# A lookup-and-interaction tower: a tenth table is looked up by matmul in three blocks, features lie 27 numbers a sample, and the tail's order is changed

## The chip, the cores and the metric

The kernel runs on one core of a Trainium2 chip, as one launch. The metric is its device time in microseconds (us). Three runs of the kernel before took 373.8 us in the median (373.67 to 376.69). One more execution was taken with the profiler; it took 375.89 us.

## What is computed

For each of 2048 samples, 26 rows of 128 numbers are looked up in 26 tables (of 1000 to 125,000 rows), by the sample's 26 IDs. With the sample's dense features they make 27 vectors; all 351 dot products of two different ones are formed. The dense features, the products and the dense features again (607 numbers) go through three layers:

```
e = stack([tbl_f[ids[:, f]] for f in range(26)], axis=1)        # 2048 x 26 x 128
x = concat(dense[:, None, :], e)                                # 2048 x 27 x 128
flat = einsum('bfd,bgd->bfg', x, x)[:, iu, ju]                  # 351 pairs, f < g
h = concat(dense, flat, dense)
h = relu(h @ W_top1 + b_top1)       # 607 x 512
h = relu(h @ W_top2 + b_top2)       # 512 x 256
y = h @ W_top3                      # 256 x 1
```

## The kernel before, in words

**Tiles and blocks.** The samples are cut into 16 tiles of 128 (t), and two tiles make one of 8 blocks (b). A tile's features stand in one of four parts of `feats`, a slot for each of the 27 vectors of each sample, the vector's 128 numbers along the partitions. They lie by twos: sample 2i at 59 i, sample 2i+1 at 59 i + 32, with a gap of five zeros between the two (`TWO`, `W`).

**Two ways to look up.** (1) GpSimd gathers rows from a table in memory (L352), 128 rows for one table and one tile, four tables to a chunk, six chunks in flight (`rows`); TensorE transposes them (`turn_rows`, L619), and ScalarE evicts them into `feats` (`empty_turn`, L379). 18 gathers are made for each of the tiles 0 and 1, 17 for each later one, 274 in all. (2) Eight small tables stay on the chip, each split into a rounded part and a rest (`round_table` on ScalarE, L365, `second_part` on VectorE, L510). VectorE compares the wanted IDs with row numbers (`one_hot`, L504, eight or ten instructions for one lookup, two buffers), and TensorE multiplies both parts with these one-hots (`look_up`, L608: 16 or 20 matmuls for the 256 samples of a block); ScalarE evicts the result (L372). A ninth table, of 1250 rows, is gathered in block 0 and looked up so in the seven blocks after it. In block 0 four tables are multiplied unsplit (L603).

**What is done with a tile.** `products` (L639) runs 128 small matmuls for each half of a tile, each of one sample's 27 columns with themselves; ScalarE evicts them to one of two buffers `diag` (L396), and VectorE turns them and picks the pairs (`make_table`, L518 to L528). TensorE turns the pairs (L648), ScalarE copies them (`copy_pairs`, L415), and then come the first layer (L659, L661; evicted at L402), the second (L670; L409) and the third (L678).

**The order.** Each engine's program is written out by hand and waits on semaphores. A tile t has four segments s. On TensorE: s = 0 products(t, 0); s = 1 products(t, 1); and in each segment some chunks of tile t+1 (the last two in s = 3) and one lookup of the next block (`LOOK_AT`: in an even tile tables 0 to 3, in an odd one 4 to 7; the ninth behind table 4). After that come, in s = 1, the second layer of tile t-1, in s = 2 its third layer and the turn of the pairs of t, and in s = 3 the first layer of t. VectorE makes the one-hots of one lookup ahead, and `make_table(t)` in s = 1. Tiles 14 and 15 have no lookups. Tile 15 has a tail of its own: both products, the second layer of tile 14, the dense matmuls (L727), the turn of pairs, the layers (L733, L740, L746).

**SP's queue.** SP loads the nine tables, the dense weights, the first IDs and the small weights, W2 among them; it then waits until the ninth table is split, because the table lies where the pair weights (`w_pairs`) go, and loads these. After that it loads IDs (`load_wanted`), dense features and stores results, tile by tile. VectorE waits for all these weights in tile 0 before it goes on.

Of the kernel before, what the change touches and what calls it, by code (L numbers as in the profile page):

```python
# [5 lines left out]
F32 = mybir.dt.float32  # L6
# [16 lines left out]
SMALL = (10, 13, 17, 19, 21, 23, 24, 25, 22)  # L23
SMALL_ROWS = (1000,) * 7 + (1250,) * 2
LARGE = tuple(f for f in range(N_TABLES) if f not in SMALL) + SMALL[-1:]
# [5 lines left out]
NS = NT - 1  # L31
# [4 lines left out]
LOOK_AT = ((0,), (1,), (2,), (3,), (4, NS), (5,), (6,), (7,))  # L36


def tables_of(b):

    return tuple(k for ks in LOOK_AT for k in ks if k < NS or b > 0)

# [16 lines left out]

W = P // GS  # L60
TWO = W + SLOTS
TWOS = P // 2
FT = TWOS * TWO + 8
# [24 lines left out]
DENSE = 4  # L88
# [7 lines left out]

def gathers_of(t, k):

    return CHUNK[k][1] - (k == NC - 1 and t >= JT)
# [34 lines left out]
def tower_program(nc, gather_ids, small_ids, dense_cols, dense_rows, small_tables, large_tables,  # L134
                  w_pairs, w_dense, w_dense2, w2, w3, b1, b2, y):
    ctx = ExitStack()
    with ctx:  # L137
# [18 lines left out]
        diag = [sb(f"diag{i}", [P, GROUPS * SLOTS]) for i in range(2)]  # L156
# [32 lines left out]
        w_in = sem("w_in")  # L189
        w1_ready = sem("w1_ready")  # L190
# [32 lines left out]
        def samples_at(at, some):  # L223

            return bass.AP(tensor=feats[:, :].tensor, offset=at, ap=[[FEAT_TILES * FT, P]] + some + [[TWO, TWOS], [W, 2]])

        def slots_of(t, w, m):

            return samples_at(t % FEAT_TILES * FT + w, [[1, m]])

        def slot_of_pair(v):
            k = LOOKS[v][1]
            return samples_at(LOOKS[v][0] % 2 * JT * FT + (1 + k if k < NS else SLOTS - 1), [[FT, JT]])

        def wanted_first(v):

            if v < WANTED:
                return wanted[v][0:CP, :].bitcast(F32)
            if v == NS - 1:
                return pairs[0:CP, 0:BS]  # L240
            return diag[1][0:CP, (v - WANTED) * BS:(v - WANTED + 1) * BS]

        def raw_table(k):

            if k == NS:
                return w1_sb[0:CP, 0:CH[k] * D]
            if k == NS - 1:
                return table[0:CP, 0:CH[k] * D]
            return feats[0:CP, 2 * FT + k * CH[k] * D:2 * FT + (k + 1) * CH[k] * D]

        def part_of(part, k):
            return part[:, CH_AT[k] * D:(CH_AT[k] + CH[k]) * D]
# [27 lines left out]
        def _(sp):  # L280
# [7 lines left out]
            def load_table(k):  # L288
                src = small_tables[k].rearrange("(p c) d -> p (c d)", c=CH[k])
                for a, b in ((0, 112), (112, CP)):  # L290
                    sp.dma_start(raw_table(k)[a:b, :], src[a:b, :]).then_inc(raw_in[k], 16)
# [11 lines left out]
            for k in range(NT):  # L303
# [53 lines left out]
        def _(act):  # L357
# [5 lines left out]
            def round_table(k):  # L363
                act.wait_ge(raw_in[k], 32)
                nc.scalar.activation(part_of(table_hi, k), raw_table(k), ACT.Copy).then_inc(hi_ready[k], 1)  # L365

            def empty_lookup(v):
                act.wait_ge(look_full, v + 1)
                if v == NS:
                    for k in range(NS):  # L370
                        act.wait_ge(lo_ready[k], 1)
                nc.scalar.activation(slot_of_pair(v),  # L372
                                     look_bank(v)[:, 0:BS].rearrange("d (j b x) -> d j b x", j=JT, x=2), ACT.Copy)\
                    .then_inc(side_read, 1)

            def empty_turn(t, k):
# [3 lines left out]
                                     turn_bank(q)[:, 0:m * P].rearrange("d (f b x) -> d f b x", f=m, x=2), ACT.Copy)\  # L380
                    .then_inc(side_read, 1)

            def place_dense(t):
                act.wait_ge(dense_in[t % DENSE], 16 * (t // DENSE + 1))
                by_sample = bass.AP(tensor=feats[:, :].tensor, offset=t % FEAT_TILES * FT,
                                    ap=[[FEAT_TILES * FT, P], [2 * TWO, GROUPS], [TWO, 2], [W, 2]])
                nc.scalar.activation(by_sample, dense[t % DENSE][:, :].rearrange("d (h j n) -> d n h j", h=2, j=2),
                                     ACT.Copy)\
# [406 lines left out]
```

## Time and profile before

| | |
|---|---|
| median of three runs | 373.8 us |
| the profiled execution | 375.89 us, of it the span from the first to the last instruction 374.1 us |
| mean granted clock of TensorE | 0.991 of full speed |
| TensorE busy (matmuls) | 351.4 us, 94% of the span |
| GpSimd busy | 263.7 us, 70% |
| VectorE busy | 245.2 us, 66% |
| ScalarE busy | 191.2 us, 51% |

In the rows below, PE is TensorE (PEld its weight loads, which overlap the matmuls), DVE is VectorE, ACT ScalarE, POOL GpSimd and SP SyncE. Busy time is an average over stages with different limits, and issuing time between two gathers is not counted as busy; so the shares alone don't say which engine ends last. "issue" is time in which an engine waited for nothing that the profile shows. A row of the timeline merges neighbouring instructions of one form.

### The profile page before, as it was taken

To read this page: it belongs to the slowest core of one execution; us is meant where nothing else is said; L and a number is where in the kernel's file an instruction comes from. 1 tells how busy PE (TensorE), PEld (TensorE's weight loads), DVE (VectorE), ACT (ScalarE), POOL (GpSimd) and SP (SyncE) were. 2 spreads that over 40 slices of the span, in tenths; PEclk is the share of its full clock that TensorE was granted. 3 is DMA by queue.
4 is the path that set the end of the run, shared out by engine and by line. 5 is a ranking of instruction groups with operands and counts; after the bars stand their busy time and mean duration, and the time that the engine had idled before them with its cause. 6 is when DMAs were issued, how large, how long until landed. Compare 5 with 4: busy or idle time off the path is not lost.

```text
span 374.1 us, 14756 instructions
## 1 busy us (share of the span) xinstructions
PE 351.4 (94%) x6474; PEld 331.4 (89%) x6474; DVE 245.2 (66%) x671; ACT 191.2 (51%) x343; POOL 263.7 (70%) x282
## 2 busy tenths in 40 slices
PE   8998879999999999998999999999999999998777
PEld 7887769989999999998989999999989999997676
DVE  5899994947668484965749394884849485741121
ACT  3476733646446374545547364455546364554322
POOL 6777777777777777777777777777777777777200
PEclk9999999999999999999999999999999999999889
DMA  8996364442334444333433424333434523222100
GB/s 174 262 253 196 81 177 91 84 103 71 82 91 85 89 79 93 81 96 77 86 77 90 97 66 107 81 92 73 87 80 85 101 75 87 53 57 53 30 4 0
DMA packets 25333, 35.02 MB, mean 94 GB/s; under 512 B 8506, under 2 KB 19154, under 8 KB 25270
## 3 DMA queue, kind: packets, MB, share of 16 engines
q0 software_dynamic: 8768, 17.97, 20.5%
q1 hardware_dynamic: 14422, 15.96, 18.1%
q8 instruction: 51, 0.84, 0.9%
q10 hardware_dynamic: 2080, 0.15, 0.5%
q14 instruction: 12, 0.10, 0.1%
HBM read 34.05 MB, written 0.01 MB: 91 GB/s over the span
## 4 chain that ended last, share of the span: by engine, by line
PE 60%; POOL 26%; issue 10%; DMA 2%; POOLq 0%; ACT 0%; DVE 0%
POOL rows L352 26%; PE side L608 24%; PE prod L639 10%; PE mlp L659 8%; PE side L619 6%; PE mlp L670 6%; PE mlp L661 3%; DMA rows<-in_tbl,ids 1%; PE mlp L678 1%; PE side L648 1%; PE prod L733 1%; DMA ids<-in_gather_ids 1%; PE side L740 0%; POOLq L137 0%; PE prod L727 0%
## 5 line engine op out<-in xcount | busy, mean ns | idle before, releaser
L352 POOL DMA_INDIRECT rows<-in_tbl,ids x274 | 262.9, 959 | 84.5 <-issue 80.8
L504 DVE TENSOR_SCALAR onehot<-wanted,row_no 125x256 fp32r<-125x256 int32 (+1 forms) x564 | 177.1, 386 | 86.4 <-PE side L608 82.8
L608 PE MATMUL side<-onehot,table_hi 125*128 125x256 f32 x566 | 142.8, 291 | 3.6 <-DVE onehot L504 1.5
L608 PE MATMUL side<-onehot,table_lo 125*128 125x256 f32 x566 | 137.8, 282 | 0.0
L608 PEld LDWEIGHTS side<-onehot,table_hi 125*128 125x128 f32 x566 | 107.8, 190 | 7.1 <-issue 7.1
L608 PEld LDWEIGHTS side<-onehot,table_lo 125*128 125x128 f32 x566 | 108.2, 191 | 0.0
L379 ACT ACTIVATE feats<-side 128x512 f32<-128x512 f32 (+2 forms) x80 | 79.3, 1031 | 3.5 <-PE side L619 2.8
L372 ACT ACTIVATE feats<-side 128x256 f32<-128x256 f32 x71 | 46.8, 659 | 62.8 <-PE side L608 52.4
L639 PE MATMUL prod<-feats 128*27 128x27 f32 (+1 forms) x4096 | 54.4, 193 | 9.2 <-issue 4.6
L639 PEld LDWEIGHTS prod<-feats 128*27 128x27 f32 (+1 forms) x4096 | 44.7, 104 | 18.5 <-issue 11.0
L518 DVE STREAM_TRANSPOSE table<-diag 128x864 f32<-128x864 f32 x16 | 32.1, 2004 | 30.1 <-ACT diag L396 30.0
L659 PE MATMUL mlp<-pairs_t,w_sb 117*128 117x128 f32 x360 | 51.3, 280 | 0.0
L619 PE MATMUL side<-ident,rows 128*128 128x128 f32 x274 | 43.0, 280 | 3.9 <-DMA rows<-in_tbl,ids 3.7
L659 PEld LDWEIGHTS mlp<-pairs_t,w_sb 117*128 117x128 f32 x360 | 46.4, 196 | 0.0
L402 ACT ACTIVATE h<-mlp,b_sb 128x128 f32<-128x128 f32 x60 | 17.1, 367 | 45.6 <-PE mlp L661 45.6
L619 PEld LDWEIGHTS side<-ident,rows 128*128 128x128 f32 x274 | 30.6, 141 | 7.4 <-DMA rows<-in_tbl,ids 4.8
L396 ACT ACTIVATE diag<-prod 128x432 f32<-128x432 f32 x32 | 17.1, 533 | 37.9 <-PE prod L639 37.8
L670 PE MATMUL mlp<-h,w_sb 128*128 128x128 f32 x240 | 30.9, 284 | 0.0
L670 PEld LDWEIGHTS mlp<-h,w_sb 128*128 128x128 f32 x240 | 29.5, 200 | 0.0
L661 PE MATMUL mlp<-dense,w_sb 128*128 128x128 f32 x120 | 23.5, 277 | 0.0
L661 PEld LDWEIGHTS mlp<-dense,w_sb 128*128 128x128 f32 x120 | 18.6, 195 | 0.0
L409 ACT ACTIVATE h<-mlp,b_sb 128x128 f32<-128x128 f32 x30 | 9.4, 363 | 18.0 <-PE mlp L670 18.0
(54 smaller groups left out, 161.5 us busy)
## 6 DMA issues: line engine op xcount, KB each, us to landing
wanted<-in_small_ids SPq DMA_DIRECT2D x63, 128.0 KB
rows<-in_tbl,ids POOLq DMA_INDIRECT x274
feats<-in_tbl SPq DMA_DIRECT2D x7, 448.0 KB
dense<-in_dense_rows SPq DMA_DIRECT2D x16, 64.0 KB, 3.5
w_sb<-in_w_pairs SPq DMA_DIRECT2D x1, 702.0 KB
table<-in_tbl SPq DMA_DIRECT2D x1, 560.0 KB
w_sb<-in_tbl SPq DMA_DIRECT2D x1, 560.0 KB
w_sb<-in_w SPq DMA_DIRECT2D x1, 512.0 KB
```

Source lines behind the costliest of these rows:

```text
L352: gp.indirect_dma_start(rows[:, q % SLOTS_OF_ROWS, f * D:(f + 1) * D], None, large_tables[g + f], bass.IndirectOffsetOnAxis(ap=ids[:, t, g ...
L372: nc.scalar.activation(slot_of_pair(v), look_bank(v)[:, 0:BS].rearrange("d (j b x) -> d j b x", j=JT, x=2), ACT.Copy)\
L379: nc.scalar.activation(slots_of(t, 1 + NS + g, m), turn_bank(q)[:, 0:m * P].rearrange("d (f b x) -> d f b x", f=m, x=2), ACT.Copy)\
L396: nc.scalar.activation(diag[t % 2][:, r * PART_COLS:(r + 1) * PART_COLS], prod[n % PRODS][:, 0:PART_COLS], ACT.Copy).then_inc(prod_read, 1)
L504: made = nc.vector.tensor_scalar(onehot[v % 2][:, c - row_nos_at(h), :], wants, row_no[:, c:c + 1], None, ALU.is_equal)
L518: nc.vector.transpose(by_row[:, :, 0:SLOTS].rearrange("p i j -> p j i"), diag[t % 2][:, :].rearrange("p (n j) -> p j n", j=SLOTS)).then_in ...
L608: last = nc.tensor.matmul(look_bank(v)[:, 0:BS], part_of(part, k)[:, c * D:(c + 1) * D], onehot[v % 2][:, c, :], start=(c == 0 and part is ...
L619: last = nc.tensor.transpose(turn_bank(q)[:, f * P:(f + 1) * P], rows[:, q % SLOTS_OF_ROWS, f * D:(f + 1) * D], ident[:, :])
L639: last = nc.tensor.matmul(prod[m % PRODS][i * W:i * W + own, g * SLOTS:(g + 1) * SLOTS], feats[:, at:at + own], feats[:, at:at + SLOTS], s ...
L659: nc.tensor.matmul(mlp[:, n * P:(n + 1) * P], w1_sb[0:PR, c * H1 + n * P:c * H1 + (n + 1) * P], pairs_t[:, c * P:(c + 1) * P], start=(c == ...
L661: last = nc.tensor.matmul(mlp[:, n * P:(n + 1) * P], w1_sb[:, PC * H1 + n * P:PC * H1 + (n + 1) * P], dense[t % DENSE][:, :], start=False, ...
L670: last = nc.tensor.matmul(mlp[:, n * P:(n + 1) * P], w2_sb[:, c * H2 + n * P:c * H2 + (n + 1) * P], h1[:, c * P:(c + 1) * P], start=(c == ...
```

## The change

Four things are done. (1) A tenth table (20, of 1250 rows) is looked up by one-hot matmuls in blocks 3, 5 and 7, in the segment of table 6, behind it; in the other blocks it is gathered as before. Its raw rows are loaded into the place of W2 and, for the last 256 columns, into `h2`, once seven lookups are done and table 6 is split; they are split in tile 0, and only then is W2 loaded. Six gathers go. (2) A sample's 27 features now lie next to each other, without the gap. (3) There is one `diag` instead of two, and three dense buffers instead of four. (4) In the tail, the second layer of tile 14 stands between the two parts of the products of tile 15, on TensorE and on ScalarE.

```diff
-LOOK_AT = ((0,), (1,), (2,), (3,), (4, NS), (5,), (6,), (7,))
+LOOK_AT = ((0,), (1,), (2,), (3,), (4, NINTH), (5,), (6, TENTH), (7,))
+TENTH_IN = (3, 5, 7)
...
-TWO = W + SLOTS
-TWOS = P // 2
-FT = TWOS * TWO + 8
+FT = P * SLOTS + 8
...
-DENSE = 4
+DENSE = 3
...
-    return CHUNK[k][1] - (k == NC - 1 and t >= JT)
+    return CHUNK[k][1] - (k == NC - 1 and t >= JT) - (k == NC - 2 and t // JT in TENTH_IN)
...
-        diag = [sb(f"diag{i}", [P, GROUPS * SLOTS]) for i in range(2)]
+        diag = sb("diag", [P, GROUPS * SLOTS])
...
         def slots_of(t, w, m):
-            return samples_at(t % FEAT_TILES * FT + w, [[1, m]])
+            at = t % FEAT_TILES * FT
+            return feats[:, at:at + P * SLOTS].rearrange("d (b w) -> d w b", w=SLOTS)[:, w:w + m, :]
...
         def raw_table(k):
+            n = CH[k] * D
+            if k == TENTH:
+                return (w2_sb[0:CP, :], 0, N1 * H2), (h2[0:CP, 0:n - N1 * H2], N1 * H2, n)
...
+            if k == NS - 2:
+                return (w2_sb[0:CP, 0:n], 0, n),
... SP
-            for k in range(NT):
+            for k in range(TENTH):
                 load_table(k)
...
-            sp.dma_start(w2_sb[:, :].rearrange("p (c n) -> p c n", c=N1),
-                         w2.rearrange("(c p) n -> p c n", c=N1)).then_inc(w_in, 16)
...
-            sp.wait_ge(lo_ready[NS], 1)
+            sp.wait_ge(first_ids_ready, 1)
+            sp.wait_ge(look_full, NS - 1)
+            sp.wait_ge(lo_ready[NS - 2], 1)
+            load_table(TENTH)
+            sp.wait_ge(lo_ready[NINTH], 1)
             sp.dma_start(w1_sb[0:PR, 0:PC * H1].rearrange("p (c n) -> p c n", c=PC),
...
+                    if t == 0 and s == 2:
+                        sp.wait_ge(lo_ready[TENTH], 1)
+                        sp.dma_start(w2_sb[:, :].rearrange("p (c n) -> p c n", c=N1),
+                                     w2.rearrange("(c p) n -> p c n", c=N1)).then_inc(w2_in, 16)
... ScalarE
-                if r == 0 and t >= 2:
-                    act.wait_ge(table_made, t - 1)
+                if r == 0 and t >= 1:
+                    act.wait_ge(table_made, t)
...
+                    if t == 0 and s == 2:
+                        round_table(TENTH)
                     if s == PAIRS_AT:
...
             read_products(LAST, 0)
+            finish_second_layer(LAST - 1)
             read_products(LAST, 1)
-            finish_second_layer(LAST - 1)
... VectorE
-                nc.vector.memset(between, 0.0).then_inc(pads_ready, 1)
-                nc.vector.memset(feats[:, i * FT + TWOS * TWO:(i + 1) * FT], 0.0).then_inc(pads_ready, 1)
+                nc.vector.memset(feats[:, i * FT + P * SLOTS:(i + 1) * FT], 0.0).then_inc(pads_ready, 1)
...
+                    if t == 0 and s == 3:
+                        second_part(TENTH)
... TensorE
-                        at = t % FEAT_TILES * FT + n // 2 * TWO + n % 2 * W
+                        at = t % FEAT_TILES * FT + n * SLOTS
...
                     if s == 1 and t >= 1:
+                        if t == 1:
+                            pe.wait_ge(w2_in, 16)
                         second_layer(t - 1)
...
             products(LAST, 0)
+            second_layer(LAST - 1)
             products(LAST, 1)
-            second_layer(LAST - 1)
```

## Rows read from the trace of the kernel before

**Rows 1.** The page's first part: busy us, share of the span, instructions.

```profile
PE 351.4 (94%) x6474; PEld 331.4 (89%) x6474; DVE 245.2 (66%) x671; ACT 191.2 (51%) x343; POOL 263.7 (70%) x282
```

**Rows 2.** The chain of waits, in order of time: start us, us, what.

```profile
264.16 0.94 POOL rows L352
...
348.13 2.48 DMA rows<-in_tbl,ids
```

**Rows 3.** The waits from 53 to 340: us in total, times, longest us.

```profile
DVE onehot L504 <- PE side L608: 82.8, 32, 5.5
POOL rows L352 <- issue: 67.7, 222, 0.3
...
PEld prod L639 <- issue: 7.0, 34, 0.4
```

**Rows 4.** The gathers' line: duration ns min/median/max, first and last start.

```profile
L352 POOL DMA_INDIRECT rows<-in_tbl,ids x274: 940/944/2021, 2.9 to 348.1; - x137
```

**Rows 5.** The timeline of TensorE at the end: start us, us, instructions, [idle before].

```profile
349.45 0.66 PE L619 MATMUL side<-ident,rows 128*128 128x128 f32 x4 [1.33 <-DMA rows<-in_tbl,ids]
350.65 0.47 PE L619 MATMUL side<-ident,rows 128*128 128x128 f32 x1 [0.55 <-DMA rows<-in_tbl,ids]
350.92 1.49 PE L659 MATMUL mlp<-pairs_t,w_sb 117*128 117x128 f32 x6
...
356.08 2.25 PE L639 MATMUL prod<-feats 128*27 128x27 f32 x242
360.41 0.30 PE L639 MATMUL prod<-feats 128*27 128x27 f32 x14 [2.08 <-issue]
360.64 3.60 PE L670 MATMUL mlp<-h,w_sb 128*128 128x128 f32 x16
...
365.05 0.49 PE L648 MATMUL side<-ident,pairs 128*117 128x128 f32 x3
```

**Rows 6.** Stretches at the end: us, busy by engine, granted clock, DMA share, GB/s.

```profile
347.20:350.60 3.40, 1.58 (x11) 1.15 (x11) 0.21 (x1) 1.85 (x4) 1.57 (x2) 1.00 0.23 58
350.60:354.10 3.50, 3.45 (x17) 3.45 (x18) 0.00 (x0) 0.97 (x2) 0.00 (x0) 0.51 0.02 5
...
360.80:364.20 3.40, 3.40 (x17) 3.40 (x18) 2.68 (x3) 0.51 (x1) 0.00 (x0) 0.51 0.02 5
```

**Rows 7.** The chain of waits, two lookups in tile 1.

```profile
60.94 4.31 PE side L608 x36
```

**Rows 8.** The timeline of TensorE around the end of tile 13.

```profile
331.78 0.71 PE L619 MATMUL side<-ident,rows 128*128 128x128 f32 x5
...
335.08 0.83 PE L659 MATMUL mlp<-pairs_t,w_sb 117*128 117x128 f32 x6
...
338.75 1.83 PE L639 MATMUL prod<-feats 128*27 128x27 f32 x128
```

**Rows 9.** The timelines of VectorE and TensorE in tile 5.

```profile
156.72 5.69 DVE L504 TENSOR_SCALAR onehot<-wanted,row_no 125x256 fp32r<-125x256 int32 x18
...
159.22 0.61 PE L678 MATMUL mlp<-h,w_sb 128*128 128x128 f32 x4
```

**Rows 10.** The timelines of VectorE and TensorE in tile 0.

```profile
44.67 2.07 DVE L504 TENSOR_SCALAR onehot<-wanted,row_no 125x256 fp32r<-125x256 int32 x7
...
50.00 8.04 DVE L504 TENSOR_SCALAR onehot<-wanted,row_no 125x256 fp32r<-125x256 int32 x26
...
47.00 0.36 PE L608 MATMUL side<-onehot,table_hi 125*128 125x256 f32 x1 [1.45 <-DVE onehot L504]
...
52.57 0.44 PE L619 MATMUL side<-ident,rows 128*128 128x128 f32 x2 [0.93 <-DMA rows<-in_tbl,ids]
```

**Rows 11.** A stretch in which the pair weights arrive: columns as in Rows 6.

```profile
46.00:48.00 2.00, 1.00 (x8) 1.03 (x9) 2.00 (x4) 0.70 (x1) 1.55 (x2) 1.00 0.92 337
```

**Rows 12.** The timelines of ScalarE and VectorE in the tail.

```profile
356.19 1.14 ACT L402 ACTIVATE h<-mlp,b_sb 128x128 f32<-128x128 f32 x4 [4.62 <-PE mlp L661]
...
363.57 0.52 DVE L528 COPY pairs<-table 128x351 f32<-128x351 f32 x1
```

**Rows 13.** The page's DMA queues: packets, MB, share of 16 engines.

```profile
q8 instruction: 51, 0.84, 0.9%
```

More of the change, by code:

```diff
@@ L21 @@
 N_TABLES = 26
-SMALL = (10, 13, 17, 19, 21, 23, 24, 25, 22)
-SMALL_ROWS = (1000,) * 7 + (1250,) * 2
-LARGE = tuple(f for f in range(N_TABLES) if f not in SMALL) + SMALL[-1:]
+SMALL = (10, 13, 17, 19, 21, 23, 24, 25, 22, 20)
+SMALL_ROWS = (1000,) * 7 + (1250,) * 3
+OTHERS = tuple(f for f in range(N_TABLES) if f not in SMALL)
+LARGE = OTHERS[:15] + SMALL[9:] + OTHERS[15:] + SMALL[8:9]
+TENTH_IN = (3, 5, 7)
 CP = 125
@@ L240, in wanted_first, with part_of @@
                 return pairs[0:CP, 0:BS]
-            return diag[1][0:CP, (v - WANTED) * BS:(v - WANTED + 1) * BS]
+            return diag[0:CP, (v - WANTED) * BS:(v - WANTED + 1) * BS]
         def raw_table(k):
-            if k == NS:
-                return w1_sb[0:CP, 0:CH[k] * D]
-            if k == NS - 1:
[L248 to L252, printed above, removed]
+            n = CH[k] * D
+            if k == TENTH:
+                return (w2_sb[0:CP, :], 0, N1 * H2), (h2[0:CP, 0:n - N1 * H2], N1 * H2, n)
+            if k == NINTH:
+                return (w1_sb[0:CP, 0:n], 0, n),
+            if k == NS - 1:
+                return (table[0:CP, 0:n], 0, n),
+            if k == NS - 2:
+                return (w2_sb[0:CP, 0:n], 0, n),
+            return (feats[0:CP, 2 * FT + k * n:2 * FT + (k + 1) * n], 0, n),
+        def part_of(part, k, a=0, b=None):
+            return part[:, CH_AT[k] * D + a:CH_AT[k] * D + (CH[k] * D if b is None else b)]
         def row_nos_at(h):
@@ L289, in load_table @@
                 src = small_tables[k].rearrange("(p c) d -> p (c d)", c=CH[k])
-                for a, b in ((0, 112), (112, CP)):
-                    sp.dma_start(raw_table(k)[a:b, :], src[a:b, :]).then_inc(raw_in[k], 16)
+                for place, x, z in raw_table(k):
+                    for a, b in ((0, 112), (112, CP)):
+                        sp.dma_start(place[a:b, :], src[a:b, x:z]).then_inc(raw_in[k], 16)
             def load_dense(t):
@@ L363, in round_table @@
             def round_table(k):
-                act.wait_ge(raw_in[k], 32)
-                nc.scalar.activation(part_of(table_hi, k), raw_table(k), ACT.Copy).then_inc(hi_ready[k], 1)
+                act.wait_ge(raw_in[k], 32 * len(raw_table(k)))
+                for place, a, b in raw_table(k):
+                    last = nc.scalar.activation(part_of(table_hi, k, a, b), place, ACT.Copy)
+                last.then_inc(hi_ready[k], 1)
             def empty_lookup(v):
@@ L384, in place_dense @@
                 act.wait_ge(dense_in[t % DENSE], 16 * (t // DENSE + 1))
[L385 to L388, printed above, removed]
+                nc.scalar.activation(slots_of(t, 0, 1)[:, 0, :].rearrange("d (n s) -> d n s", s=GS),
+                                     dense[t % DENSE][:, :].rearrange("d (s n) -> d n s", s=GS), ACT.Copy)\
                     .then_inc(dense_placed, 1)
@@ L509, in second_part @@
                 dve.wait_ge(hi_ready[k], 1)
-                nc.vector.tensor_tensor(part_of(table_lo, k), raw_table(k), part_of(table_hi, k).bitcast(F32),
-                                        ALU.subtract).then_inc(lo_ready[k], 1)
+                for place, a, b in raw_table(k):
+                    last = nc.vector.tensor_tensor(part_of(table_lo, k, a, b), place,
+                                                   part_of(table_hi, k, a, b).bitcast(F32), ALU.subtract)
+                last.then_inc(lo_ready[k], 1)
             def make_table(t):
@@ L602, in look_up @@
                     for c in range(CH[k]):
-                        last = nc.tensor.matmul(look_bank(v)[:, 0:BS], raw_table(k)[:, c * D:(c + 1) * D],
+                        last = nc.tensor.matmul(look_bank(v)[:, 0:BS], raw[:, c * D:(c + 1) * D],
                                                 onehot[v % 2][:, c, :].bitcast(F32), start=(c == 0), stop=(c == CH[k] - 1))
```

45 lines of the change are left out of this document (24 added, 21 removed).

## The prediction, made before the change was run

> **What bounds the kernel now.** I read the page first: TensorE is busy for 94% of the span, far ahead of the others [rows 1]. The chain of waits says something else: from 264 us to the last look-up it runs through GpSimd's gathers, one after another (68 of them), and then through the landing of the last one [rows 2]. So two engines claim the end. The waits between 53 and 340 us decide it: in this stretch GpSimd has only its 0.3 us of issue per gather, and TensorE waits for no gather at all; what it loses there are short stops in the products, 7.0 us in 34 of them [rows 3]. Both therefore run free side by side. GpSimd's 274 gathers go from 2.9 to 348.1 us, one each (348.1 - 2.9) / 273 = 1.26 us [rows 4], and TensorE's own work paces the tiles. They meet only in tile 14, which has no lookups: there TensorE runs out of work and waits 1.33 and 0.55 us for the last rows, and then runs the first layer of tile 14 in 356.08 - 350.92 = 5.16 us [rows 5]. That is slow because the clock fell: in the stretch before, TensorE was busy 1.58 of 3.4 us, and the granted clock of the next one is 0.51; it falls a second time at 360.8 us, behind a gap of 2.08 us [rows 5, 6]. So the gathers cost the end 1.9 us of waiting and a slow first layer. All else is TensorE.
>
> **The change, part by part.** The sum is made against the profiled execution, 375.9 us (span 374.1); the median of the runs is 373.8, so I add the difference to that.
>
> *Three more lookups on TensorE.* 36 matmuls of this form take 4.31 us, 0.1195 each [rows 7]; 3 lookups of 20 are **+7.2**. Nothing covers them, because TensorE has no idle time for them before tile 14. Six transposes go: 0.71 us for five, 0.14 each [rows 8], **-0.8**.
>
> *Their one-hots.* The tenth table stands behind lookup 6 in an odd tile, so VectorE makes its ten one-hots right after that tile's make_table, in the place where it now makes those of lookup 7. In tile 5 that place begins at 156.72, and ten cost 10 x 5.69 / 18 = 3.16, so they end at 159.88. TensorE is through lookup 6 at 159.22 [rows 9] and now goes on with the third layer; it would stand at the new lookup instead. From VectorE's last one-hot to the first matmul on it I take the 0.26 us of tile 0, 47.00 - (44.67 + 2.07) [rows 10]. The wait is 159.88 + 0.26 - 159.22 = 0.92 us, and the pattern of an odd tile repeats: **+2.8** for three. Ends: 0, if VectorE comes earlier, and 3 x 3.16 = 9.5, if nothing overlaps. I take the rows' own offset. The one-hots of lookup 7 then end 3.4 us later, while TensorE has 2.4 us of lookup and 1.6 of small work ahead of it: no second wait.
>
> *The start.* The tenth table (640 KB, four DMAs) is queued on SP ahead of the pair weights, once table 6 is split; VectorE passes its wait for these weights by 50.00 and makes the eight one-hots of lookup 11 until 50.00 + 8/26 x 8.04 = 52.47, just in time for TensorE, which is held there by rows that let it go on at 52.57 [rows 10]. At the 337 GB/s of the weights' own burst [rows 11] 640 KB are 1.9 us, and most of it comes ahead of that burst; two feature memsets no longer stand ahead on VectorE. I take **+0.3**; ends 0 (no gain, since the rows of tile 1 hold TensorE until 52.57 in any case) and +2 (the whole transfer on the path). Behind SP's new wait for the split table in tile 0 stand the next IDs, wanted in tile 1 only; ScalarE's rounding (two instructions) stands ahead of copy_pairs of tile 0, under the same gather wait; W2 then has until the second layer in tile 1. These three I cost at nothing; without that cover they are the upper end.
>
> *GpSimd.* Six gathers of 1.26 us are 7.6 us: the last would issue at 340.6 us, while TensorE comes later than now. Its waits for rows go, **-1.9**, and with no idle stretch ahead the first layer of tile 14 runs as that of tile 13 does, 338.75 - 335.08 = 3.67 us [rows 8]: **-1.5** (ends -1.5 and 0). With gathers beside them 128 products take 1.83 us [rows 8]; without, 242 take 2.25 [rows 5], that is 1.19 for 128. Tile 14's products would run without: 0.64 for each part. A gap like the one below stands in its second part and can grow as the first shrinks, so I take one: **-0.6** (ends -1.3 and +0.5).
>
> *The tail.* Products of tile 15 start at 356.08 and end at 360.71 with the gap of 2.08 in them [rows 5]. ScalarE has the first layer's output ready 1.25 us after that start [rows 12], so the new order is 1.3 + 1.8 (second layer at full clock, half of the 3.6 here) + 1.2 = 4.3. I read the gap as TensorE waiting for instructions: the instruction queue made 51 transfers for its 12,948 matmuls and weight loads, one per 254 [rows 13], and 512 products come here without a pause. With the second layer between them some 0.3 is left: 4.6, as now. Behind the products, the pairs are ready 364.09 - 360.71 = 3.4 us later [rows 12], but TensorE, on second layer and dense matmuls at half clock, turns them only at 365.05 [rows 5]; that 0.96 goes. On the other side TensorE now has only the 8 dense matmuls in those 3.4 us and is otherwise idle, as it was for much of 347.2 to 350.6, ahead of the first fall [rows 6]. So I let the clock fall once more, behind the products instead of in them. A fall here lasts about 3.4 us and costs up to half of that; part of it will lie under waits: +0.96. Together **0**; ends -1.0 (the clock holds) and +2.8 (gap and fall both). The Trainium skill ("Runtime: NRT & Kernel Launch", section "Instruction fetch mechanics") has instructions fetched ahead in blocks of 256, the crossing mostly hidden. The count per transfer agrees, the hiding does not: by that rule the gap is something else and need not close, a tail 1.8 us longer.
>
> *Without cost.* The features' new layout keeps all matmul shapes and both strides of the evictions far apart; ScalarE, which writes them, is busy half the time [rows 1]. One diagonal buffer and three dense buffers ask for work done a tile ago.
>
> Sum: 7.2 - 0.8 + 2.8 + 0.3 - 1.9 - 1.5 - 0.6 + 0 = **+5.5**: 381.4 for the profiled execution, **379.3 us** for the median.
>
> **The rivals.** *GpSimd decides.* The chain's last third is gathers [rows 2]; if TensorE followed them, six fewer would give 373.8 - 7.6 = 366.2. It decides if TensorE waits for rows before tile 14; against it stands that there is no such wait in 287 us [rows 3]. 0.11.
>
> *The one-hots are in time and the tail keeps its gain.* Then 5.5 - 2.8 - 1.0 = +1.7, 375.5 us. For it: VectorE is idle 82.8 us in the stretch, waiting for TensorE [rows 3]; against it, it is just not idle at that place [rows 9]. 0.20.
>
> *The start goes wrong:* table, rounding and pair weights land behind each other and lookup 11, at present in time to 0.1 us [rows 10], and first_layer(0) come 2 to 4 us late: 5.5 + 3 - 0.3 gives 382.0. 0.08.
>
> *The gap stays* wherever the second layer is put (TensorE's pause belongs to the products and not to what stands ahead of them): the tail's 4.6 is then 6.4, +1.8, 381.1. For it: nothing in the rows names what ends the gap [rows 5]; against it, the tiles with other work between the parts lose 7.0 us in 34 stops, 0.2 each [rows 3]. 0.03. The rule of "Runtime: NRT & Kernel Launch" in the Trainium skill would have it so.
>
> **The numbers.** My forecast has 0.58; its own range is 377 to 382 by the ends of the waits and the tail. A measurement of this kernel can tell about 1% from no change (370.1 to 377.5). Faster is the first rival, 0.11. Same is the second, 0.20, with 0.07 of the forecast's lower end: 0.27. Slower is the rest, 0.62. A range of 374.5 to 382.5 leaves out the first rival and the outer parts of the others.
>
> **What would show it.** TensorE with no wait for rows after 60 us; three waits of about 0.9 us for one-hots, in tiles 5, 9 and 13; first layer of tile 14 in 3.7 us at full clock; last gather well before tile 14's products; the gap in the last products under 0.5 us, the last turn of pairs right behind the pairs. Wrong: TensorE waiting for rows in the middle, a first layer of tile 0 later than 56 us, or products that change their pace with the layout.

## The result and the profile after

The changed kernel takes **388.5 us** in the median of ten runs (384.7 to 390.9), the kernel before on the same chip 374.6 us (373.5 to 377.8): a ratio of 1.034, 95% interval 1.029 to 1.039. The ratio, taken from fast executions alone, stands for 12.7 us; the two medians differ by 13.9. It is slower, as forecast, but by over twice the 5.5, and outside the range. The profiled execution took 389.47 us, its span is 387.7.

By the page's first part TensorE is busy for 360.5 us, 93% of the span, against 94% in [rows 1]; the shares don't tell where the time went. So I compare when TensorE starts the products of certain tiles, in the timeline of each kernel's trace (us). The last five kernels are experiments, told in the next section.

| kernel | tile 1 | tile 5 | tile 6 | tile 14 | tile 15 | end |
|---|---|---|---|---|---|---|
| before | 58.4 | 143.9 | 167.0 | 338.8 | 356.1 | 374.1 |
| changed | 63.0 | 150.1 | 176.0 | 354.5 | 368.7 | 387.7 |
| layout alone | 59.7 | 145.9 | 168.9 | 341.8 | 355.5 | 372.8 |
| load alone | 62.0 | 148.2 | 171.0 | 343.5 | 356.7 | 374.6 |
| lookups alone | 60.0 | 146.7 | 172.4 | 350.0 | 366.0 | 383.5 |
| changed, old tail | 60.3 | 147.4 | 173.9 | 352.8 | 367.7 | 385.9 |
| changed, no load | 58.2 | 145.1 | 171.2 | 349.5 | 362.8 | 383.4 |

From before to changed, 13.6 us are: start +4.6; tiles 1 to 4 +1.6; three stretches with a tenth lookup (tiles 5, 9, 13) +2.8, +3.1, +3.0; the tiles between them +0.6; tile 14 -3.1; tail +1.0.

*Start.* The timelines of SP, VectorE and TensorE in tile 0 of the changed kernel (start us, us, ..., [idle before]):

```profile
42.78 0.78 SPq L303 DMA_DIRECT2D w_sb<-in_tbl  x2
...
44.44 0.37 SPq L332 DMA_DIRECT2D w_sb<-in_w_pairs  x1
...
54.00 5.01 DVE L524 TENSOR_SCALAR onehot<-wanted,row_no 125x256 fp32r<-125x256 int32 x16 [4.12 <-DMA w_sb<-in_w_pairs]
...
47.66 0.80 PE L641 MATMUL side<-ident,rows 128*128 128x128 f32 x4 [2.31 <-DMA rows<-in_tbl,ids]
...
55.09 1.54 PE L641 MATMUL side<-ident,rows 128*128 128x128 f32 x6 [3.02 <-DMA rows<-in_tbl,ids]
```

TensorE's last wait for rows ends at 55.09, not at 52.57 as in [rows 10], and VectorE's one-hots of lookup 11 begin at 54.00 instead of 50.00. The first layer of tile 0 then begins at 59.33 instead of 54.76: a sign of being wrong that the prediction had named. The stretches of the changed kernel (columns as in [rows 6]) show why, and what came on top:

```profile
45.00:52.00 7.00, 4.69 (x27) 4.36 (x25) 4.80 (x10) 2.41 (x5) 5.27 (x6) 0.76 1.00 264
...
48.00:51.00 3.00, 3.00 (x16) 3.00 (x15) 1.80 (x4) 1.21 (x1) 2.39 (x3) 0.51 1.04 270
55.00:58.20 3.20, 3.11 (x13) 2.78 (x14) 3.20 (x12) 1.72 (x2) 2.39 (x3) 0.50 0.22 53
```

The DMA engines are full for 7 us; the same stretch of the kernel before reads

```profile
45.00:52.00 7.00, 3.93 (x27) 3.08 (x27) 6.93 (x18) 3.05 (x5) 5.47 (x6) 1.00 0.73 241
```

The tenth table, the pair weights and the gathers of tile 1 share these engines, so the rows land later; and behind both waits TensorE works at a granted clock of 0.51 and 0.50, the lower of its two levels (1.2 GHz).

*Middle.* The waits of the whole span:

```profile
POOL rows L370 <- PE side L641: 10.4, 10, 2.6
...
PE side L630 <- DVE onehot L524: 1.7, 3, 0.7
...
PE side L630 <- ACT pairs_t L433: 1.2, 5, 0.2
```

GpSimd now waits for TensorE to free its buffers, 10.4 us in all (2.4 in the kernel before), and its last gather issues at 348.25 us, no earlier than before (348.13), though there are six fewer. No turn of rows waits for a gather after 60 us.

*End.* The timeline of TensorE:

```profile
360.14 0.66 PE L641 MATMUL side<-ident,rows 128*128 128x128 f32 x4 [2.58 <-issue]
...
368.68 1.27 PE L661 MATMUL prod<-feats 128*27 128x27 f32 x128
369.98 2.05 PE L692 MATMUL mlp<-h,w_sb 128*128 128x128 f32 x16
371.96 1.53 PE L661 MATMUL prod<-feats 128*27 128x27 f32 x128
374.22 1.13 PE L751 MATMUL prod<-dense,w_sb 128*128 128x128 f32 x8 [0.72 <-ACT diag L414]
376.91 0.59 PE L670 MATMUL side<-ident,pairs 128*117 128x128 f32 x3 [1.56 <-DVE pairs L550]
378.07 4.56 PE L757 MATMUL prod<-pairs_t,w_sb 117*128 117x128 f32 x24 [0.58 <-ACT pairs_t L433]
```

The waits for the last rows and the gap in the last products [rows 5] are gone. But a gap of 2.58 stands behind tile 14's products (1.20 in the kernel before, inside them), and TensorE idles 0.72 and 1.56 us in the tail; the first layer of tile 15 then takes 4.56 us, at a clock of 0.51 (379.2 to 382.6 us).

### The profile page after: what moved, and what is told of

It reads as the page before. It is cut to its first block, busy times and chain, and to the rows that moved or that the text cites. A ratio compares the mean times of both kernels' runs of the same rounds, so it can differ in the third digit from the quotient of the medians.

```text
span 387.7 us, 14908 instructions
## 1 busy us (share of the span) xinstructions
PE 360.5 (93%) x6528; PEld 339.9 (88%) x6528; DVE 253.0 (65%) x699; ACT 200.0 (52%) x348; POOL 258.5 (67%) x276
## 4 chain that ended last, share of the span: by engine, by line
PE 73%; POOL 9%; DVE 7%; issue 6%; DMA 2%; ACT 2%; DVEq 0%
PE side L630 30%; PE prod L661 12%; PE mlp L681 10%; POOL rows L370 9%; PE side L641 7%; PE mlp L692 6%; DVE onehot L524 5%; PE mlp L683 3%; DVE table L540 2%; DMA rows<-in_tbl,ids 2%; PE mlp L700 2%; PE prod L757 1%; ACT pairs_t L433 1%; PE side L670 1%; ACT y_sb L439 1%
## 5 line engine op out<-in xcount | busy, mean ns | idle before, releaser
L370 POOL DMA_INDIRECT rows<-in_tbl,ids x268 | 257.6, 961 | 89.9 <-issue 78.4
L524 DVE TENSOR_SCALAR onehot<-wanted,row_no 125x256 fp32r<-125x256 int32 (+1 forms) x594 | 185.1, 384 | 95.3 <-PE side L630 86.9
L630 PE MATMUL side<-onehot,table_hi 125*128 125x256 f32 x596 | 152.8, 294 | 4.4 <-DVE onehot L524 1.7
L630 PE MATMUL side<-onehot,table_lo 125*128 125x256 f32 x596 | 147.0, 285 | 0.0
L630 PEld LDWEIGHTS side<-onehot,table_hi 125*128 125x128 f32 x596 | 115.4, 194 | 8.7 <-issue 6.6
L630 PEld LDWEIGHTS side<-onehot,table_lo 125*128 125x128 f32 x596 | 115.7, 194 | 0.0
L392 ACT ACTIVATE feats<-side 128x256 f32<-128x256 f32 x74 | 50.9, 688 | 71.3 <-PE side L630 60.5
L399 ACT ACTIVATE feats<-side 128x512 f32<-128x512 f32 (+3 forms) x80 | 82.5, 1078 | 8.3 <-PE side L641 7.7
L692 PE MATMUL mlp<-h,w_sb 128*128 128x128 f32 x240 | 29.3, 275 | 0.0
L692 PEld LDWEIGHTS mlp<-h,w_sb 128*128 128x128 f32 x240 | 28.1, 192 | 0.1
L683 PEld LDWEIGHTS mlp<-dense,w_sb 128*128 128x128 f32 x120 | 18.2, 191 | 0.0
```

The source lines that it names most:

```text
L370: gp.indirect_dma_start(rows[:, q % SLOTS_OF_ROWS, f * D:(f + 1) * D], None, large_tables[g + f], bass.IndirectOffsetOnAxis(ap=ids[:, t, g ...
L392: nc.scalar.activation(slot_of_pair(v), look_bank(v)[:, 0:BS].rearrange("d (j b) -> d j b", j=JT), ACT.Copy)\
L399: nc.scalar.activation(slots_of(t, 1 + NS + g, m), turn_bank(q)[:, 0:m * P].rearrange("d (f b) -> d f b", f=m), ACT.Copy)\
L524: made = nc.vector.tensor_scalar(onehot[v % 2][:, c - row_nos_at(h), :], wants, row_no[:, c:c + 1], None, ALU.is_equal)
L630: last = nc.tensor.matmul(look_bank(v)[:, 0:BS], part_of(part, k)[:, c * D:(c + 1) * D], onehot[v % 2][:, c, :], start=(c == 0 and part is ...
L683: last = nc.tensor.matmul(mlp[:, n * P:(n + 1) * P], w1_sb[:, PC * H1 + n * P:PC * H1 + (n + 1) * P], dense[t % DENSE][:, :], start=False, ...
```

## The experiments

Ratios are to the kernel before, timed on the same chip, with their 95% intervals; nine of the fourteen rest on four executions of the experiment, and every trace is of one. "Changed" is 1.034.

**The tail's exchange alone**, on the kernel before:

```diff
             products(LAST, 0)
-            products(LAST, 1)
             second_layer(LAST - 1)
+            products(LAST, 1)
... and the same exchange on ScalarE
```

> The kernel before with one edit: in the tail the second layer of tile 14 stands between the two parts of the products of tile 15, on TensorE and ScalarE. The trace of the changed kernel takes 19.0 us from the first product of tile 15 to the end of the span (368.68 to 387.7), that of before 18.0 (356.08 to 374.1). Theory A, the order itself costs it (the second layer is no longer under VectorE's work on the pairs, and the clock falls for the first layer of tile 15): about +1 us, 375.6, with a gap in the last products under 0.5 us and a granted clock of about 0.5 in the matmuls on the pairs. Theory B, as predicted, the gap of 2.08 us goes and pays for the rest: 0 to -1 us, 373.6 to 374.6. Theory C, the tail is slow for another reason in the changed kernel (where the clock's fall happens to lie): this run is 1 us or more faster than before.

Ratio 1.0095 (1.0059 to 1.0131). The gap in the last products is down to 0.21. Its timeline behind them:

```profile
363.71 0.99 PE L648 MATMUL side<-ident,pairs 128*117 128x128 f32 x3 [1.56 <-DVE pairs L528]
365.28 5.15 PE L733 MATMUL prod<-pairs_t,w_sb 117*128 117x128 f32 x24 [0.58 <-ACT pairs_t L415]
```

The gap closes, and the exchange costs time all the same, as by theory A but more of it: the first layer takes 5.15 us at the fallen clock (0.50 from 363.1 to 369.9 us).

**The layout alone**, W2 early (nine tables; 27 numbers a sample, one diagonal buffer, three dense buffers; table 6 read in where W2 goes, W2 loaded in tile 0 at 45.5 us):

```diff
-FT = TWOS * TWO + 8
+FT = P * SLOTS + 8
...
+                    if t == 0 and s == 2:
...
+                        sp.dma_start(w2_sb...).then_inc(w2_in, 16)
```

> The kernel before with nine tables, but with 27 numbers a sample, one diagonal buffer, three dense buffers, table 6 loaded where W2 goes, and W2 loaded in tile 0. Between tiles 1 and 5, before any lookup of the tenth table, the changed kernel falls back by another 1.5 us (4.6 to 6.1 us behind before), and its evictions take 1238 instead of 1163 ns and 688 instead of 659. Theory A, the layout costs nothing on the path and that drift has another cause: 374.6, within 1.5 us. Theory B, the layout slows products or evictions all along: with 1.5 us in four tiles, 4 to 6 us over sixteen, 379 to 381. In both, evictions longer by 30 to 75 ns.

Ratio 1.0095 (1.0061 to 1.0128), which looked like a cost of the layout; but TensorE waits here for the rows of tile 1, behind W2:

```profile
53.86 1.54 PE L617 MATMUL side<-ident,rows 128*128 128x128 f32 x6 [4.85 <-DMA rows<-in_tbl,ids]
```

**The layout alone, W2 behind the rows of tile 1** (the line "layout alone" of the table):

```diff
-                    if t == 0 and s == 2:
+                    if t == 0 and s == 3:
...
-                        sp.wait_ge(look_full, NS - 1)
+                        sp.wait_ge(turn_full, 2 * NC)
                         sp.dma_start(w2_sb...).then_inc(w2_in, 16)
```

> The kernel before with the new layout of the features, one diagonal buffer and three dense buffers, nine tables; table 6 is read in where W2 goes, and W2 comes once the rows of tile 1 are turned (in the layout run above it came before them). Theory A, the layout costs nothing and the 3.0 us of that run were W2's transfer ahead of the rows: products of tile 1 at 58.4 to 59.5 us, ratio 0.998 to 1.004. Rival B, slower evictions (1238 instead of 1163 ns for 128x512) or the one diagonal buffer hold TensorE: ratio 1.008 or more with products of tile 1 in time.

Ratio 0.9989 (0.9963 to 1.0015): the layout costs nothing, though ScalarE's 128x512 evictions take 1238 ns instead of 1163. By these two runs W2's transfer alone, ahead of the rows, costs 1%. But its run has only four executions, and the load alone, told below, starts tile 1 as late with a larger transfer there and costs 0.3%; so the 1% is not settled.

**The tenth table behind the pair weights:**

```diff
-            load_table(TENTH)
             sp.wait_ge(lo_ready[NINTH], 1)
...
+                    if t == 0 and s == 0:
+                        load_table(TENTH)
... and ScalarE rounds the table one segment later
```

> The changed kernel, but SP sends the pair weights and the next IDs first and the tenth table behind them, and ScalarE rounds it one segment later. In the changed kernel VectorE waits 4.12 us for the pair weights, until 54.0, TensorE waits 3.02 us for gathered rows, until 55.1, and products of tile 1 start 4.6 us later than before. Theory A, the order on SP's queue is the cause: VectorE's wait goes, products of tile 1 start within 1.5 us of before (58.4), and the kernel gains 3 to 4.5 us, 384 to 385.5. Theory B, the extra 640 KB delay the gathers wherever they come in: TensorE's wait for rows in tile 0 stays over 2 us, the gain is under 1.5 us, 387 or more.

Ratio 1.042 (1.038 to 1.046). VectorE's wait for the weights is gone, but TensorE waits for rows until 54.92, 4.52 us at one stretch, and starts tile 1 at 63.0 us as in the changed kernel: this transfer delays the gathers in either place (theory B).

**The tenth table and W2 behind the rows of tile 1:**

```diff
-            load_table(TENTH)
...
-                    if t == 0 and s == 2:
+                    if t == 0 and s == 3:
+                        sp.wait_ge(turn_full, 2 * NC)
+                        load_table(TENTH)
+                    if t == 1 and s == 0:
                         sp.wait_ge(lo_ready[TENTH], 1)
                         sp.dma_start(w2_sb...)
... and ScalarE and VectorE split the table in tile 1
```

> The changed kernel, but SP sends the tenth table only when TensorE has turned the last rows of tile 1, and W2 behind its split in tile 1. In the run with the table behind the pair weights VectorE's wait was gone, yet TensorE waited 4.5 us for the rows of tile 1, and in the run with the layout alone, where W2 came in at 45.5, 4.9 us. Theory B of that run, bulk on SP's queue at 43 to 50 us delays the rows of tile 1 whatever it is: without it the wait in tile 0 is under 2 us and products of tile 1 start within 1.5 us of before (58.4); 3 to 4 us less than the changed kernel, 384.5 to 385.5, if W2 is there by the second layer in tile 1. Theory C, the rows are late for another reason (the layout, the memory's place): no change.

Ratio 1.0358 (1.0323 to 1.0393). The waits for rows in tile 0 are back to 1.47 and 0.35 us, which confirms what delayed them. The clock falls there all the same (0.5 for 6.8 us from 51.0), so that tile 1 starts at 60.8; and W2 now comes too late, and the gain is lost in tile 1:

```profile
75.75 2.50 PE L691 MATMUL mlp<-h,w_sb 128*128 128x128 f32 x10 [3.86 <-DMA w_sb<-in_w]
```

**VectorE's wait for the weights moved to the tail:**

```diff
-                            dve.wait_ge(w_in, 4 * 16)
...
+            dve.wait_ge(w_in, 4 * 16)
             for n in range(1, N1, 2):
```

> The changed kernel with VectorE's wait for the pair weights moved from tile 0 to the tail, where they are long there. Theory A, the rows of tile 1 hold TensorE and VectorE's wait of 4.1 us lies beside that: the one-hots of lookup 11 are ready by 53 us, the waits for rows stay at 2 to 3 us each, products of tile 1 start at 62 to 63 us, ratio 1.034 as the changed kernel. Rival B, it is VectorE's wait that makes the start late: the 2.5 us by which its one-hots were late go, products of tile 1 at 60 us, ratio 1.027.

Ratio 1.0331 (1.0262 to 1.0401), as the changed kernel's, but tile 1 began at 59.3 us, with waits for rows of 2.15 and 1.42 us. So neither theory is borne out as it stands: the start is that of rival B, the ratio that of theory A. The runs with one block, with the tenth lookup behind table 7 and with the old tail settle it. They leave the changed kernel's start as it is, VectorE waits 1.7 to 2.3 us for the weights in their traces, and still tile 1 starts at 59.8 to 60.3 us, behind waits for rows of 3.4 to 3.6 us in all, as here (3.6). In these traces VectorE's wait is worth 1 us at most, and the 63.0 of the changed kernel's trace is a late execution: the last rows of tile 1 were turned from 52.6 us here and from 55.1 there.

**The tenth lookup behind table 7 instead of 6:**

```diff
-LOOK_AT = (..., (6, TENTH), (7,))
+LOOK_AT = (..., (6,), (7, TENTH))
```

> The changed kernel, but the tenth table is looked up behind table 7 in the last segment of an odd tile, not behind table 6 in the one before. Per block with the lookup the changed kernel loses 2.8 to 3.1 us. Theory A, 2.4 of them are matmuls and the rest the wait for one-hots made behind make_table and for the bank behind copy_pairs: without these waits 0.5 to 0.9 us less a block, 386 to 387. Theory B, VectorE is late at any place, as two lookups stand behind each other: the wait moves and nothing is gained, 388.5.

Ratio 1.0309 (1.0267 to 1.0351). The stretches of tiles 5, 9 and 13 grow by 2.2 to 2.4 us instead of 2.8 to 3.1; 20 matmuls are 2.4 [rows 7]. TensorE waits 0.4 us in all for one-hots instead of 1.7. That is theory A in the trace, 0.7 us less a block; the ratios differ by 1.1 us, inside their intervals.

**One block instead of three:**

```diff
-TENTH_IN = (3, 5, 7)
+TENTH_IN = (7,)
```

> The changed kernel, but the tenth table is looked up in block 7 alone, not in 3, 5 and 7; in the other two blocks it is gathered as before. The loads and the tail stay. Theory A, each lookup costs TensorE 2.9 us (2.4 of matmuls and 0.5 to 0.9 of waits, less 0.2 of transposes): 5.8 us less than the changed kernel, about 383 on a chip where before takes 374. Theory B, GpSimd takes over once four of the six gathers are back: then TensorE waits for rows in tile 14 again, and the gain is 3 us or less, 385.5 or more.

Ratio 1.0168 (1.0119 to 1.0216): theory A; two lookups fewer are 1.7%, 6.4 us, 3.2 each.

**The changed kernel with the old tail** (second layer behind both products again):

> The changed kernel with the tail of before (both parts of the products of tile 15, then the second layer of tile 14). The exchange alone, on the kernel before, cost 3.6 us in the median and 2.1 us in the trace (20.1 us from the first product of tile 15 to the end, against 18.0). Theory A, that cost is the order's own (TensorE idle behind the products, the clock down for the matmuls on the pairs) and is in the changed kernel too: 2 to 3.5 us less, 385 to 386.5, and a tail of 17 to 18 us. Theory B, in the changed kernel the tail is 19.0 us for the most part because of what comes ahead: under 1 us.

Ratio 1.0311 (1.0271 to 1.0352): 1.0 us under the changed kernel, between the two theories and inside the intervals. The traces are clearer: from the first product of tile 15 to the end, the eight kernels with the exchange and nothing put into its waits took 19.0 to 20.5 us (the changed one among them), the six with the old order 17.2 to 18.2.

**The exchange, with TensorE kept at work in the tail** by do-nothing matmuls, on the kernel of the first experiment:

```diff
+            stay_awake(6, tail_l2_bank(0))
             pe.wait_ge(prod_read, PARTS * TILES)
...
+            stay_awake(13, tail_l2_bank(0))
             turn_pairs(LAST)
+            stay_awake(5, tail_l2_bank(0))
```

> The kernel before with the exchanged tail, as in the run with the tail alone, and with matmuls that do nothing (24, on a bank that is free) in TensorE's waits behind the last products and around the turn of pairs. Theory A, the exchange costs time by the clock, which falls behind the products (granted 0.5 from 363.1 for 6.8 us, 5.15 us for the 24 matmuls on the pairs instead of 2.94): the clock holds, the tail is 2.2 us shorter than in the run without them, 375.4 or less. Theory B, it costs time by the order (second layer no longer beside VectorE): the clock holds, but the time stays over 376.5.

Ratio 1.0035 (1.0014 to 1.0056). The clock holds, and the first layer takes 2.84 us; but the 13 are through only at 366.70, 1.7 us behind the pairs. By these ratios the fallen clock is over half of what the exchange costs, 0.6 of 0.95%; by the next run's, 0.4.

**The same with 6 for 13, and filling ahead of the last two groups of rows:**

```diff
-            stay_awake(13, tail_l2_bank(0))
+            stay_awake(6, tail_l2_bank(0))
...
+                        if t == LAST - 1 and s == 3:
...
+                            stay_awake(CHUNK[k][1], prod[PARTS * LAST % PRODS])
                         turn_rows(t + 1, k)
```

> The kernel before with the second layer between the last products and do-nothing matmuls on the identity (0.24 us each) in TensorE's waits: 6 ahead of the last tile's dense matmuls, 6 ahead of its turn of pairs (13 in the earlier run, which were through 1.8 us late), 5 behind it, and 4 and 2 ahead of the last two groups of rows of tile 15, where it waits 1.33 and 0.55 us. Theory A, what the exchange cost is the clock that falls in the waits behind the products, and before it in the wait for rows: with the clock held through the tail and through the first layer of tile 14 (3.7 us instead of 5.2) the time is 1.7 us under the earlier run's for the shorter filling and 1.3 for the first layer: ratio 0.995 to the kernel before, faster than it by a little. Rival B, the tail's length is set by the pairs and the chain of layers behind them, not by the clock: ratio 1.003 as in the earlier run, or more.

Ratio 1.0052 (1.0023 to 1.0081). Rival B holds. The granted clock is 1.00 from 355 us to the end and no gap over 0.3 us is left, and still the tail takes 17.7 us, no less than the 17.2 that the old order takes in the layout alone:

```profile
359.89 0.31 PE L637 MATMUL prod<-feats 128*27 128x27 f32 x15 [2.12 <-issue]
360.13 2.05 PE L668 MATMUL mlp<-h,w_sb 128*128 128x128 f32 x16
...
363.66 0.59 PE L646 MATMUL side<-ident,pairs 128*117 128x128 f32 x3 [0.58 <-DVE pairs L529]
364.82 2.94 PE L733 MATMUL prod<-pairs_t,w_sb 117*128 117x128 f32 x24 [0.58 <-ACT pairs_t L416]
```

In this old order the second layer lies in the wait for the pairs, costs nothing and keeps TensorE at work; the exchange puts it in the place of a gap of the same length.

**The changed kernel without the tenth table's load**, its lookups reading the ninth's parts:

```diff
-            load_table(TENTH)
...
+                        sp.wait_ge(turn_full, 2 * NC)
                         sp.dma_start(w2_sb...)
...
+                k = min(k, NINTH)
```

> The changed kernel without the tenth table's load, its rounding and its split: its three lookups read the ninth table's parts instead (so what they look up is not the reference's), and W2 comes only once the rows of tile 1 are turned, ahead of everything that wants it. All 60 matmuls, all one-hots and the missing gathers stay. Theory A, the 4.6 us that the products of tile 1 come later are the price of loading this table and W2 in the first 50 us: these products start at 58.4 to 59.5 us as before (63.0 in the changed kernel), TensorE's wait for rows ahead of them is under 1.5 us, and the time is 4 us under the changed kernel's, 384.4 us, ratio 1.026 to the kernel before. Rival B, the start is late for another reason (the three dense buffers, the layout, code loading): products of tile 1 at 62 us or later and a ratio of 1.034.

By the trace theory A: products of tile 1 at 58.2 us, the span 4.3 us shorter than the changed kernel's one late execution. By the ratio it gains only 1.0 us (1.0311; 1.0256 to 1.0366), and the interval, from four executions, holds both theories.

**The lookups alone** (the kernel of the last experiment, with the old tail):

> The changed kernel with the tail of before and without the tenth table's load, rounding and split (its lookups read the ninth's parts, so what they look up is not the reference's; W2 comes behind the rows of tile 1): of the change's costs only the 60 matmuls with their one-hots are left. Theory A, the terms are a start of 3 to 4.6 us, lookups of 9 us and a tail of 1 to 2, and the relief of tile 14 is in no ordinary execution: against the run of the layout alone (span 372.8) this has 9.2 us of lookups and nothing else, a span of 382 us, 383.8 us in all, ratio 1.026 to the kernel before, with the products of tile 1 at 58.4 to 59.7 us. Rival B, start and tail are worth only what the medians of the two runs without them showed, 2.4 and 0.5 us: 385.6 us, ratio 1.030. Rival C, the waits for the last rows do give way to the lookups by 3 to 4 us, as the prediction had it: 380 us, ratio 1.015.

Ratio 1.0263 (1.0233 to 1.0294), theory A: 9.8 us, and nothing of the relief that rival C wanted. In tile 14:

```profile
356.06 1.01 PE L637 MATMUL side<-ident,rows 128*128 128x128 f32 x4 [2.85 <-issue]
356.87 3.07 PE L688 MATMUL mlp<-h,w_sb 128*128 128x128 f32 x16
```

**The load alone** (nobody looks the tenth table up, all 274 gathers are made, old tail):

```diff
-TENTH_IN = (3, 5, 7)
+TENTH_IN = ()
```

> The changed kernel with the tail of before and no lookup of the tenth table at all: its rows are gathered in all blocks, as before, and loading, rounding and splitting the table in the start stay, and so does W2's later load. Theory A, the load costs 3 to 4.6 us in the start and nothing gives them back: products of tile 1 at 62 to 63 us, ratio 1.009 to 1.012. Rival B, TensorE's slack against the gathers in tile 14 takes up what comes late in the start: ratio 0.999 to 1.003, with products of tile 1 at 62 to 63 us and of tile 15 within 1 us of before.

Ratio 1.0030 (1.0004 to 1.0056), theory B: tile 1 starts at 62.0 us, 3.6 later than before, tile 15 at 356.7, 0.6 later. Without lookups of the tenth table, what is late in the start is given back in tile 14.

## Why the prediction was right and wrong

**Direction and middle: right.** The three stretches cost 8.9 us; 7.2 + 2.8 - 0.8 = 9.2 were predicted. The near match is in part luck: TensorE waits for the three one-hots 1.7 us (0.31, 0.69, 0.72) where 2.8 were put, and three of the five waits of 0.24 us for ScalarE's copies of the pairs, which I had not seen, stand in these stretches: 7.2 + 1.7 + 0.7 - 0.8 = 8.8. No wait for rows after 60 us, the first layer of tile 14 in 3.77 us at full clock: as forecast. Not as forecast: the last gather was to issue at 340.6 us and issued at 348.25, as GpSimd now waits for the buffers that TensorE frees; it is still 6.2 us ahead of tile 14's products.

**The start: a step that failed**, +0.3 predicted, +4.6 in the two executions compared, 1.0 to 1.8 us by the ratios of three pairs of kernels with and without the load. I priced the transfer as one burst ahead of another (1.9 us at 337 GB/s, the rate of the two busiest microseconds) and looked for who waits for the pair weights. I left out the third user of the same engines, the gathers of tile 1, for which TensorE was waiting already [rows 10]: 264 GB/s over 7 us, rows turned 2.5 us later in these two executions, and a clock that fell twice behind the waits. Over all traces TensorE's waits for rows in tile 0 add up to 0.6 to 2.2 us in the seven kernels without a bulk transfer ahead of the rows, and to 3.4 to 5.3 us in the seven with the table's load there. The clock is not the load's alone: it falls once in this place in four of the seven without it. The Trainium skill ("DMA: Bandwidth & Descriptors", section "Issuing engines are not separate DMA queues") has transfers from SP and from GpSimd interleave on the same 16 engines; the trace agrees: in the 7 us with a DMA share of 1.00, 0.84 of it is the queue of SP's transfers and 0.16 that of the gathers. The third rival had the size of the two executions (2 to 4 us late), but as a chance of 0.08 and with weights and rounding as its mechanism. 4.6 is also above what most executions show: the seven without such transfers start tile 1 at 58.2 to 60.0 us, the seven with the table's load there at 59.3 to 63.0, on average some 2 us later; and between the ratios of "lookups alone" and "changed, old tail" lie 1.8 us (1.0263 to 1.0311, their intervals overlapping a little).

**Tile 14: the step that failed most.** The term -4.0 (-1.9, -1.5 and -0.6) is real in the two traces, -3.1 from before to changed, and missing in the time: the lookups alone were to cost 9.2 - 4.0 = 5.2 us, and cost 9.8. I took it as something that the six gathers give. The table shows what it is: without lookups of the tenth table tile 15 starts at 355.3 to 357.0 us in seven kernels, whether tile 14 starts at 338.8 or 343.5. The last gather issues at 347.3 to 348.6 us in all of them. Only the two traces in which TensorE is early (tile 14 at 338.8 and 339.2) wait for the last rows, 1.9 and 2.0 us, and have the clock fall behind that; in the five that come 2.8 to 4.8 us later it waits for no row and the clock holds. So an early TensorE loses its lead there, and a late one gets its lateness back. The execution that I read was an early one. In the layout alone, with all its gathers, tile 14 already takes 13.7 us instead of 17.3, with the same time for the whole: nothing is left there for the change to gain. Against it the lookups alone add 10.7 us of span: 8.2 up to tile 14, 2.3 in tile 14 (the gap of 2.85 and a slow second layer), 0.2 in the tail. So the time of most executions, to which I carried the difference, moves by nearly the full price of the lookups.

That gap is the "one like the one below" for which I took -0.6 as the middle; measured, the term is +0.2. Where no gather slows the products, 2.58 us are lost in tile 14, 2.85 in the lookups alone and 2.12 in the tail of the layout alone. No run took the fetch of instructions away, but the traces bear my reading out. Behind 60 us, the 16 of them hold 29 stops of over 1 us in which TensorE waits for nothing that the profile shows, and every one ends 1.2 to 1.6 us after a transfer of the instruction queue has ended, though these come only every 5 us or so. In the kernel before the transfer runs from 358.00 to 358.94 and the stop ends at 360.41; in the changed kernel it runs from 357.46 to 358.75 and the stop ends at 360.14. The Trainium skill ("Runtime: NRT & Kernel Launch", section "Instruction fetch mechanics") has fetching mostly hidden. The traces agree for most transfers, as one to three of the 47 or 48 behind 60 us in each trace end such a stop, but not for the products at the end.

**The rivals.** That GpSimd decides was true of one place, the end of tile 14 in the kernel before; six gathers fewer are no gain there, as TensorE now comes later than the rows. The gap of the fourth rival left the last products, where the second layer now stands, and a larger one stands in tile 14, where nothing does. The second rival fell with both of its conditions, and the products keep their pace in the new layout: tiles 1 to 13 take 282.1 us in the layout alone, 280.3 to 282.4 in four kernels of the old layout.

**The tail: 0 predicted, +1.0 in the executions compared, and about +2 over all traces.** The gap closed to 0.25 and the clock fell behind the products, as put. The mistake is the balance: I credited 0.96 for a turn of pairs that was late only because the clock had fallen in the execution I read, and bounded the fall by half of 3.4 us. It costs 1.6 (4.56 instead of 2.94) to 2.2 us (5.15).

**Summed up by the ratios:** lookups 9.8 us (1.0263), the load 1.8 on top, the exchange 1.0, together the ratio's 3.4%, 12.7 us. Against the 5.2, 0.3 and 0 of the prediction, tile 14's missing relief is 4.6 of the 7.2 us that the forecast was short, the start 1.5, the tail 1.0. The last two are near the limit of these measurements, and they don't add freely: alone the load is 1.1 and the exchange 3.6. The 1.6 us of tiles 1 to 4 stay open: their program is the same, and over all kernels but one that stretch took 85.5 to 87.3 us (in the one with the late W2, 92.2).

No version tried beats the kernel before; the layout alone equals it.

## What to carry to other kernels

Before a saving at the end is added to a sum, ask what pins that place: if it starts at the same time however late the work ahead is, the wait is slack, to be used once, and one execution shows only how early it came. A load put "before it is needed" was paid here by the engine that waited for DMA at that moment, on another queue. A gap of idle time is worth filling only with work that does not already hide somewhere else.

## What the runs showed of the hardware

TensorE's clock fell behind waits that I had not thought enough: after idle times of 2.31 and 3.02 us in the start, 2.85 in tile 14 of the lookups alone, and 0.72 and 1.56 in the tail, for 3.4 us each (6.8 in the tail of the exchange alone) at a granted clock of about 0.5. But it held behind 2.58 us in tile 14 of the changed kernel, and behind 2.12 and 2.36 us in the tails of the layout alone and of the lookups alone; so the length of one wait does not tell. The rows of tile 1 were turned 2.5 us apart by executions with the same gathers and transfers (52.6 to 55.1 us). Stops of TensorE by 1.0 to 2.9 us in runs of small products end right behind a transfer of the instruction queue. And 128 products took 1.27 us without gathers beside them, 1.83 with them [rows 8].
